# Linear attention over 16 images of 256 x 64 x 64: the output bias is added by GpSimd instead of ScalarE

## Chip, core and metric

One Trainium2 chip (trn2), one core of it. The metric is device microseconds of one execution; lower is better.

## What is computed

```
x = x + conv(groupnorm(x))              # groupnorm: 32 groups, no affine part
# conv, with N = 64*64 positions, C = 256 channels, for each of B = 16 images:
qkv = w_qkv @ x                         # q, k, v interleaved by three
q, k = relu(q), relu(k);  v = [v, 1]    # a column of ones for the denominator
kv  = k.T @ v                           # 256 x 257
out = (q @ kv);  out = out[:, :256] / (out[:, 256:] + 1e-5)
y   = w_proj @ out.T
y   = (y - bn_mean) * bn_gamma / sqrt(bn_var + 1e-5) + bn_beta
```

The constant part of the last line, beta - mean * scale per channel, is the bias that this case is about: it is one vector of 256 numbers, held as `obias` (128 partitions x 2 halves of the channels), and is added to x ahead of the final sum.

## The kernel before

Everything is fp32 in and out; matmuls are done with pairs of f16 tiles (a high and a low half of each operand, three products per pair). An image is eight chunks of 512 positions; there are 128 chunks, numbered g. The program is software-pipelined over **slots** s of two **halves** each (half u = 2s + i, i = 0 or 1). In a half of the steady part TensorE does, in this order, the keys of one unit (256 positions: `keys`, L837 to L839), the sums k.T @ x of the unit before (`sums`, L856 to L858), the queries of a unit ten slots older (`queries`, L880 to L882) and one output tile of 128 channels x 512 positions of a chunk twelve slots older (`outputs`, L907 to L909). Once in eight slots `product` (L922 to L924) multiplies the sums of an image with the projection.

The other engines feed it, each in a fixed order written out by hand:

- **ScalarE** (`act`): `k_hi` (L458) rounds the keys to f16, `cast_hi` (L452) makes the high half of a chunk of normalised x, `q_relu` (L470) applies relu to the queries and sums them up, `q_hi` (L479) scales and rounds them. `add_bias` (L460 to L465) adds `obias` to the raw x of a chunk in place, in `xs`: two ACTIVATE instructions of 128 x 512, one for each half of the channels, each of which counts up `s_xb`. It runs in the second half (i = 1) of a slot, between `k_hi` or the split and `q_relu`.
- **GpSimd** (`pool`): `normalise(g)` (L389, two TENSOR_SCALAR of 128 x 512 into `xn`), then `split_lo(g)` (L395), which waits for the cast of ScalarE and writes xn minus its high half, the low half. Once an image `queries_weights` (L404, L409) follows.
- **VectorE** (`dve`): `denominators` (L679 and the reciprocal L682) between `q_relu` and `q_hi`; `finish` (L705), which waits for the output tile and for `s_xb`, and writes x + bias + scale * y into `xs`; `k_lo` (L674), `q_lo` (L688); `channel_stats` (L622); and once an image three stages of group statistics: the second begins at L650 and runs over L651, L652, L653, L656, L658, L660, the third ends with the signal `s_norm` that lets GpSimd normalise the next image. `sums_out` (L710 to L724) reads the sums of an image, and TensorE's first `sums` of the next image waits for its last instruction, L724.
- **SyncE**: all large transfers: loads, stores (after `finish`), and the transposes of x, q and weights by DMA (`turn_x`, `turn_q`).

Which chunk gets its bias in which slot stands in a table, `bias_at`. From slot 10 on, slots with s mod 8 = 1 or 4 take two chunks, those with 2, 3, 5 and 6 take one, and those with 0 and 7 none:

```
bias_at[slot] = range(due, min(due + (2 if slot % NCH in (1, 4) else 1), NC))
```

`finish` of chunk g comes twelve to thirteen slots after its keys; an assertion under the table keeps the biases at least one slot ahead of it. The slot in which ScalarE casts chunk g is slot g - 1, so GpSimd's `split_lo(g)` falls in slot g - 1 too. Chunk, image and slot numbers below count from 0.

Of the kernel before, what the change touches and what calls it, by code (L numbers as in the profile page):

```python
# [7 lines left out]
ALU = mybir.AluOpType  # L8
ACT = mybir.ActivationFunctionType
# [10 lines left out]
def attention_program(nc, x, w_qkv, w_proj, gamma, beta, bn_mean, bn_var, out):  # L20
    B, C, HH, WW = x.shape
    N = HH * WW
    H = C // P
# [13 lines left out]
    NC = NCH * B  # L37
    QLAG = NCH + 2
    OLAG = NCH + 4
    LEAD = NCH + 3  # L40
    XR = 3 * NCH
# [8 lines left out]
    BIASES = NCH + 2  # L50
    bias_at = {}
# [49 lines left out]
    with ctx:  # L101
        def sb(name, shape, dt=F32):
            return ctx.enter_context(nc.sbuf_tensor(name, shape, dt))

        def sem(name):
            return ctx.enter_context(nc.semaphore(name))

        xs = sb("xs", [P, XR, H, CH])
# [46 lines left out]
        obias = sb("obias", [P, H])  # L155
# [24 lines left out]
        def ps_k(unit):  # L180
            return ps[:, 2 + unit % (KR if unit < WIDE else 2), :].rearrange("p (n c) -> p n c", n=2)
# [20 lines left out]
        def ps_two(bank):  # L202
            return ps[:, bank, :].rearrange("p (g c) -> p g c", g=H)
# [20 lines left out]
        s_consts = sem("s_consts")  # L224
# [10 lines left out]
        s_xhi = sem("s_xhi")  # L235
        s_xlo = sem("s_xlo")
        s_xt = [sem(f"s_xt{k}") for k in range(2)]
        s_k = sem("s_k")
        s_khi = sem("s_khi")
        s_klo = sem("s_klo")  # L240
# [24 lines left out]
        s_xb = sem("s_xb")  # L265
# [8 lines left out]
        def split_count(g, i=1, n=1):  # L274
            if g < 2:
                return 1 + [step[0::2] for step in steps].index((g, (2 * i + n + 1) * P if g == i == 0 else (i + 1) * CH // 2))
            return g + 1 + len(steps) - 2
# [3 lines left out]
        def weights_behind(b):  # L281
            return NCH * (b + 1) + 1
# [89 lines left out]
        @block.gpsimd  # L372
        def _(pool):
            nc.gpsimd.memset(ident[:, :], 0.0).then_inc(s_id, 1)
            pool.wait_ge(s_id, 1)
            nc.gpsimd.affine_select(out=ident[:, :], in_=ident[:, :], compare_op=ALU.not_equal, fill=1.0,
                                    base=0, pattern=[[-1, P]], channel_multiplier=1).then_inc(s_id, 1)
            pool.wait_ge(s_wthi, 1)
            pool.wait_ge(s_wk32, 1)
            nc.gpsimd.tensor_tensor(wkl[:, :, :], wk32[:, :, :], wkh[:, :, :], ALU.subtract).then_inc(s_wtlo, 1)  # L380

            def normalise(g, at=slice(0, CH)):
                b = g // NCH
                pool.wait_ge(s_norm, b + 1)
                pool.wait_ge(s_xlo, split_count(g - 1) if g > 1 else split_count(1, 0))
                if b > 1 and g - 1 == weights_behind(b - 1):
                    pool.wait_ge(s_wqlo, H * b)
                for h in range(H):
                    nc.gpsimd.tensor_scalar(xn[:, h, at], xs[:, g % XR, h, at], gneg[:, b % 2, h:h + 1],  # L389
                                            grstd[:, b % 2, h:h + 1], ALU.add, ALU.mult).then_inc(s_xn, 1)  # L390

            def split_lo(g, i=1, at=slice(0, CH)):
                pool.wait_ge(s_xn, H * split_count(g, i))
                pool.wait_ge(s_xhi, split_count(g, i))
                nc.gpsimd.tensor_tensor(xsp[:, g % SR, :, 1, at], xn[:, :, at], xsp[:, g % SR, :, 0, at],  # L395
                                        ALU.subtract).then_inc(s_xlo, 1)

            def queries_weights(b):
                g = weights_behind(b)
                product = xn[:, 0, :].rearrange("p (h c) -> p h c", h=H)  # L400
                pool.wait_ge(s_ksr, b + 1)
                pool.wait_ge(s_xlo, split_count(min(g, NC - 1)))
                for h in range(H):
                    nc.gpsimd.tensor_scalar(product[:, h, :], wnq[:, h, :], ksr[:, h:h + 1], None, ALU.mult  # L404
                                            ).then_inc(s_wqf, 1)
                for h in range(H):
                    pool.wait_ge(s_wqf, H * (b - 1) + h + 1)
                    pool.wait_ge(s_wqhi, H * b + h + 1)
                    nc.gpsimd.tensor_tensor(bx[:, 1, 1, :, h, :], product[:, h, :].rearrange("p (i c) -> p i c", i=H),  # L409
                                            bx[:, 1, 0, :, h, :], ALU.subtract).then_inc(s_wqlo, 1)  # L410

            normalise(1, slice(CH // 2, CH))
            split_lo(1, 1, slice(CH // 2, CH))
            for g in range(2, NC):
                normalise(g)
                split_lo(g)
                if g >= 2 * NCH and g == weights_behind(g // NCH - 1):
                    queries_weights(g // NCH - 1)
            queries_weights(B - 1)

        @block.scalar
        def _(act):
            A = nc.scalar
# [30 lines left out]
            def k_hi(u):  # L454
                act.wait_ge(s_k, u + 1)
                if u >= KR:
                    act.wait_ge(s_sum, u - KR + 1)
                A.activation(khi[:, u % KR], ps_k(u), ACT.Relu).then_inc(s_khi, 1)  # L458

            def add_bias(g):  # L460
                act.wait_ge(s_xlo, split_count(g))
                act.wait_ge(s_xhi, split_count(g))
                for h in range(H):
                    A.activation(xs[:, g % XR, h, :], xs[:, g % XR, h, :], ACT.Identity,  # L464
                                 bias=obias[:, h:h + 1], scale=1.0).then_inc(s_xb, 1)  # L465

            def q_relu(u):
                act.wait_ge(s_q, u + 1)
# [38 lines left out]
            for s in range(NC + OLAG):  # L507
                for i in range(2):
                    u = 2 * s + i
                    uq = 2 * (s - QLAG) + i  # L510
                    if u > 2 * NC and uq < 2 * NC:
                        q_relu(uq)
                    if 0 <= uq - 1 < 2 * NC:
                        q_hi(uq - 1)
                    if u < 2 * NC:
                        k_hi(u)
                    if u in split_at:
                        if u < CASTS:
                            split_hi(split_at[u])
                        else:  # L520
                            cast_hi(split_at[u])
                    if u == 2 * NCH + 1 or (s > NCH and s % NCH == 0 and s <= NC and i == 0):
                        sums_out(s // NCH - 1)
                        queries_weights(s // NCH - 1)
                    if s == 1 and i == 0:
                        act.wait_ge(s_wt, 3)
                        A.activation(pvt[:, 0], ps_two(7), ACT.Copy, scale=SPLIT).then_inc(s_wthi, 1)
                    if i == 1:
                        if s == BIASES:
                            act.wait_ge(s_consts, 1)  # L530
                        for g in bias_at.get(s, ()):
                            add_bias(g)
                    if i == 1 and s == NCH - 3:
                        act.wait_ge(s_bnv, 1)
                        A.activation(bs[:, 1, :], bs[:, 0, :], ACT.Sqrt).then_inc(s_bnsqrt, 1)
                        group_std(1)
                    if i == 1 and s > NCH and s % NCH == NCH - 2 and s + 2 < NC:
                        group_std(s // NCH + 1)
                    if s > 2 and s % NCH == 2 and s <= NC + 2 and i == 0:
                        product_hi(s // NCH - 1)  # L540
                    if 0 <= uq < 2 * NC and u <= 2 * NC:
                        q_relu(uq)

        @block.vector
        def _(dve):
# [3 lines left out]
            def step(ins):  # L549
                set_up[0] += 1  # L550
                ins.then_inc(s_set, 1)
                dve.wait_ge(s_set, set_up[0])
# [47 lines left out]
            def vectors():  # L600
                dve.wait_ge(s_bnsqrt, 1)
                step(V.reciprocal(bs[:, 2, :], bs[:, 1, :]))
                newton(V, step, bs[:, 2, :], bs[:, 0, :], bs[:, 3, :], bs[:, 4, :], bs[:, 5, :])
                step(V.tensor_tensor(bs[:, 6, :], bs[:, 5, :], bn[:, 0, :], ALU.mult))
                step(V.tensor_tensor(bs[:, 7, :], bs[:, 6, :], bn[:, 2, :], ALU.mult))
                step(V.tensor_tensor(obias[:, :], bn[:, 1, :], bs[:, 7, :], ALU.subtract))
                step(V.tensor_scalar(oscale[:, :], bs[:, 6, :], 1.0 / LIFT, None, ALU.mult))
                step(V.tensor_tensor(oscale[:, :], oscale[:, :], pmax[:, :], ALU.mult))

# [379 lines left out]
```

## Time and profile before

| what | value |
|---|---|
| median of 3 runs | 1403.05 us (1402.25 to 1403.34) |
| the profiled execution: its time | 1404.91 us |
| its span in the trace | 1403.1 us |
| TensorE busy | 1373.4 us, 98% |
| VectorE busy | 967.9 us, 69% |
| ScalarE busy | 887.1 us, 63% |
| GpSimd busy | 509.2 us, 36% |
| mean granted TensorE clock | 0.998 |

The page gives busy time as a share of the span. A TensorE that is busy for 98% of it leaves little to win, so the questions of such a profile are where its few idle microseconds lie, and how late each engine that feeds it is against the moment when TensorE wants its result. Those are read from the timeline: one line for each instruction, start and duration in us, and in brackets the idle time before it with what ended it.

### The profile page before, as it was taken

What the parts mean: (1) busy time and instruction counts of PE and PEld (TensorE: products, weight loads), DVE (VectorE), ACT (ScalarE), POOL (GpSimd) and SP (SyncE); (2) the same over time, 40 slices, a digit from 0 to 9 for tenths busy, and PEclk for the clock granted to TensorE, in tenths of its full rate; (3) what the DMA queues carried; (4) which work ended last, traced back from release to release, by engine and by line L of the source; (5) the groups of instructions that cost most, each with busy time, mean ns of one, the idle gap of its engine ahead of it and who ended that gap; (6) DMA issues with size and microseconds to landing.
All of it is one profiled execution on the core that took longest, in us unless ns stands there. A gap on an engine that the chain in (4) does not pass through costs nothing.

```text
span 1403.1 us, 29801 instructions
## 1 busy us (share of the span) xinstructions
PE 1373.4 (98%) x10971; PEld 1076.5 (77%) x10971; DVE 967.9 (69%) x2229; ACT 887.1 (63%) x2301; POOL 509.2 (36%) x448
## 2 busy tenths in 40 slices
PE   4999999999999999999999999999999999999998
PEld 3887777777777777777777777777777777777764
DVE  7867767676676766767677676767767677664565
ACT  3466665656666666665666666566666666666674
POOL 2643434334243333533333343342433334343100
PEclk9999999999999999999999999999999999999999
DMA  9888989989899998999989899899999989887668
GB/s 274 189 153 170 222 210 200 206 186 230 198 203 211 198 213 190 211 210 195 215 189 226 197 208 203 195 220 196 201 217 192 222 192 219 187 169 150 134 166 210
DMA packets 641969, 279.85 MB, mean 199 GB/s; under 512 B 575136, under 2 KB 576416, under 8 KB 641824
## 3 DMA queue, kind: packets, MB, share of 16 engines
q1 hardware_dynamic: 640736, 277.94, 90.1%
q8 instruction: 87, 1.43, 0.4%
q14 instruction: 58, 0.48, 0.1%
q10 hardware_dynamic: 1088, 0.00, 0.1%
HBM read 68.16 MB, written 67.11 MB: 96 GB/s over the span
## 4 chain that ended last, share of the span: by engine, by line
PE 86%; ACT 2%; DMA 1%; DVE 0%; issue 0%; ACTq 0%; DVEq 0%
PE ps L907 7%; PE ps L909 7%; PE ps L908 7%; PE ps L880 7%; PE ps L882 7%; PE ps L881 7%; PE ps L856 7%; PE ps L857 7%; PE ps L858 7%; PE ps L837 7%; PE ps L839 7%; PE ps L838 7%; DMA xsp<-late 1%; ACT xs L464 1%; ACT late L479 1%; ACT ps L470 0%
## 5 line engine op out<-in xcount | busy, mean ns | idle before, releaser
L395 POOL TENSOR_TENSOR xsp<-xn,xsp 128x1024 f16<-128x1024 f32 (+1 forms) x127 | 269.0, 2118 | 663.2 <-ACT xsp L452 623.7
L479 ACT ACTIVATE late<-ps,rden 128x256 f16<-128x256 f32 x512 | 214.4, 470 | 269.3 <-DVE rden L682 266.2
L674 DVE SCALAR_TENSOR_TENSOR klo<-ps,khi 128x512 f16<-128x512 f32 x256 | 177.0, 691 | 217.6 <-ACT khi L458 217.2
L856 PE MATMUL ps<-xt,khi 128*128 128x257 f16 x1024 | 279.7, 273 | 3.4 <-DMA xt<-xsp 2.1
L837 PE MATMUL ps<-wkh,xsp 128*128 128x256 f16 x1024 | 280.0, 273 | 0.7 <-DVE xsp L752 0.7
L838 PE MATMUL ps<-wkl,xsp 128*128 128x256 f16 x1024 | 280.0, 273 | 0.0
L858 PE MATMUL ps<-xt,klo 128*128 128x257 f16 x1024 | 279.8, 273 | 0.0
L839 PE MATMUL ps<-wkh,xsp 128*128 128x256 f16 x1024 | 279.8, 273 | 0.0
L857 PE MATMUL ps<-xt,khi 128*128 128x256 f16 x1024 | 279.3, 273 | 0.0
L880 PE MATMUL ps<-by,xsp 128*128 128x256 f16 x1024 | 279.1, 273 | 0.1
L881 PE MATMUL ps<-by,xsp 128*128 128x256 f16 x1024 | 279.1, 273 | 0.0
L882 PE MATMUL ps<-by,xsp 128*128 128x256 f16 x1024 | 279.1, 273 | 0.0
L470 ACT ACTIVATE ps<-ps 128x256 f32<-128x256 f32 x512 | 192.2, 376 | 111.5 <-PE ps L882 111.5
L389 POOL TENSOR_SCALAR xn<-xs,gneg,grstd 128x512 f32<-128x512 f32 (+1 forms) x254 | 192.1, 765 | 137.5 <-DVEq L668 98.3
L688 DVE SCALAR_TENSOR_TENSOR late<-ps,rden,late 128x256 f16<-128x256 f32 x512 | 222.0, 475 | 7.9 <-ACT late L479 7.8
L679 DVE TENSOR_SCALAR lifted<-den,deps 128x2 f32<-128x2 f32 x256 | 101.6, 397 | 134.7 <-ACT ps L470 130.1
L705 DVE SCALAR_TENSOR_TENSOR xs<-ps,oscale,xs 128x512 f32<-128x512 f32 x255 | 190.8, 749 | 5.2 <-PE ps L909 5.2
L907 PE MATMUL ps<-late,mt 128*128 128x512 f16 x480 | 181.9, 379 | 1.5 <-DMA late<-late 1.5
L458 ACT ACTIVATE khi<-ps 128x512 f16<-128x512 f32 x256 | 152.7, 597 | 48.2 <-PE ps L839 46.9
L908 PE MATMUL ps<-late,mt 128*128 128x512 f16 x480 | 181.9, 379 | 0.0
L909 PE MATMUL ps<-late,mt 128*128 128x512 f16 x480 | 181.9, 379 | 0.0
L464 ACT ACTIVATE xs<-xs,obias 128x512 f32<-128x512 f32 x256 | 166.9, 719 | 0.0
(120 smaller groups left out, 1850.1 us busy)
## 6 DMA issues: line engine op xcount, KB each, us to landing
xs<-in_x SPq DMA_DIRECT2D x128, 512.0 KB, 4.2
out<-xs SPq DMA_DIRECT2D x127, 512.0 KB, 3.3
xt<-xsp SPq DMA_TRANSPOSE x256, 3.4
late<-late SPq DMA_TRANSPOSE x120, 4.6
late<-in_L_conv_w_qkv SPq DMA_DIRECT2D x3, 256.0 KB, 9.9
late<-in_L_conv_w_proj SPq DMA_DIRECT2D x1, 256.0 KB, 11.1
by<-bx SPq DMA_TRANSPOSE x16, 4.6
out<-xs SPq DMA_DIRECT2D x1, 256.0 KB, 2.5
```

What stands on the lines that cost most here:

```text
L837: T.matmul(k_out, x_hi[:, h, at], wkh[:, h, :], start=(h == 0), stop=False)
L838: T.matmul(k_out, x_hi[:, h, at], wkl[:, h, :], start=False, stop=False)
L839: last = T.matmul(k_out, x_lo[:, h, at], wkh[:, h, :], start=False, stop=(h == H - 1))
L856: T.matmul(ps_sum(h), kh, ones, start=(first and n == 0), stop=False)
L857: T.matmul(ps_sum(h)[:, 0:C], kh, lo, start=False, stop=False)
L858: last = T.matmul(ps_sum(h), kl, ones, start=False, stop=(final and n == 1))
L880: T.matmul(q_out, x_hi[:, h, at], wq[:, 0, h, :], start=(h == 0), stop=False)
L881: T.matmul(q_out, x_hi[:, h, at], wq[:, 1, h, :], start=False, stop=False)
L882: last = T.matmul(q_out, x_lo[:, h, at], wq[:, 0, h, :], start=False, stop=(h == H - 1))
L907: T.matmul(ps[:, 6 + i, :], mt[:, b % 2, h, 0, at], q_high, start=(h == 0), stop=False)
L908: T.matmul(ps[:, 6 + i, :], mt[:, b % 2, h, 0, at], q_low, start=False, stop=False)
L909: last = T.matmul(ps[:, 6 + i, :], mt[:, b % 2, h, 1, at], q_high, start=False, stop=(h == H - 1))
```

## The change

`add_bias` moves from ScalarE's program into GpSimd's. The operation becomes a TENSOR_SCALAR with one operation (add, no second one) of 128 x 512, in place, two for each chunk. The table `bias_at` stays. GpSimd takes the biases of slot g - 1 right behind `split_lo(g)`, and the ones of slots 127 to 139 after its loop, behind `queries_weights` of the last image. A new semaphore, `s_obias`, is set by VectorE once the bias vector exists, and GpSimd waits for it once, at chunk 11. `finish` waits for `s_xb` as it did.

```diff
@@ gpsimd
+            def add_bias(g):
+                pool.wait_ge(s_xlo, split_count(g))
+                pool.wait_ge(s_xhi, split_count(g))
+                for h in range(H):
+                    nc.gpsimd.tensor_scalar(xs[:, g % XR, h, :], xs[:, g % XR, h, :], obias[:, h:h + 1], None,
+                                            ALU.add).then_inc(s_xb, 1)
...
                 split_lo(g)
                 if g >= 2 * NCH and g == weights_behind(g // NCH - 1):
                     queries_weights(g // NCH - 1)
+                if g == BIASES + 1:
+                    pool.wait_ge(s_obias, 1)
+                for chunk in bias_at.get(g - 1, ()):
+                    add_bias(chunk)
             queries_weights(B - 1)
+            for slot in range(NC - 1, NC + OLAG):
+                for chunk in bias_at.get(slot, ()):
+                    add_bias(chunk)
@@ scalar
-            def add_bias(g):
-                act.wait_ge(s_xlo, split_count(g))
-                act.wait_ge(s_xhi, split_count(g))
-                for h in range(H):
-                    A.activation(xs[:, g % XR, h, :], xs[:, g % XR, h, :], ACT.Identity,
-                                 bias=obias[:, h:h + 1], scale=1.0).then_inc(s_xb, 1)
...
-                    if i == 1:
-                        if s == BIASES:
-                            act.wait_ge(s_consts, 1)
-                        for g in bias_at.get(s, ()):
-                            add_bias(g)
@@ vector
                 step(V.tensor_tensor(obias[:, :], bn[:, 1, :], bs[:, 7, :], ALU.subtract))
+                dve.sem_inc(s_obias, 1)
```

What this does to the order of the instructions, at the three places that matter. First GpSimd in the last image's stretch of the loop, where before it alternated between `xn` (normalise) and `xsp` (low half); `xs<-xs,obias` is the bias. Before:

```order
L404 TENSOR_SCALAR xn<-wnq,ksr 128x256 x2
L409 TENSOR_TENSOR bx<-xn,bx 128x2x128 x2
L389 TENSOR_SCALAR xn<-xs,gneg,grstd 128x512 x2
L395 TENSOR_TENSOR xsp<-xn,xsp 128x2x512
L389 TENSOR_SCALAR xn<-xs,gneg,grstd 128x512 x2
L395 TENSOR_TENSOR xsp<-xn,xsp 128x2x512
```

and of the change:

```order
L412 TENSOR_SCALAR xn<-wnq,ksr 128x256 x2
L417 TENSOR_TENSOR bx<-xn,bx 128x2x128 x2
L390 TENSOR_SCALAR xn<-xs,gneg,grstd 128x512 x2
L396 TENSOR_TENSOR xsp<-xn,xsp 128x2x512
L403 TENSOR_SCALAR xs<-xs,obias 128x512 x4
L390 TENSOR_SCALAR xn<-xs,gneg,grstd 128x512 x2
L396 TENSOR_TENSOR xsp<-xn,xsp 128x2x512
L403 TENSOR_SCALAR xs<-xs,obias 128x512 x2
```

So two or four adds now stand between a low half and the next chunk's normalising. Second, the end of GpSimd's program, which before stopped with L409:

```order
L396 TENSOR_TENSOR xsp<-xn,xsp 128x2x512
L403 TENSOR_SCALAR xs<-xs,obias 128x512 x2
L412 TENSOR_SCALAR xn<-wnq,ksr 128x256 x2
L417 TENSOR_TENSOR bx<-xn,bx 128x2x128 x2
L403 TENSOR_SCALAR xs<-xs,obias 128x512 x20
```

The last twenty adds follow one another with no wait that is still open. Third, the end of ScalarE's program, `ps,den` being `q_relu` and `late` being `q_hi`. Before:

```order
L470 ACTIVATE ps,den<-ps 128x256 x2
L479 ACTIVATE late<-ps,rden 128x2x128 x2
L464 ACTIVATE xs<-xs,obias 128x512 x4
L479 ACTIVATE late<-ps,rden 128x2x128 x2
L101 UNCONDITIONAL_BRANCH
```

and of the change:

```order
L487 ACTIVATE late<-ps,rden 128x2x128 x2
L478 ACTIVATE ps,den<-ps 128x256 x2
L487 ACTIVATE late<-ps,rden 128x2x128 x4
L101 UNCONDITIONAL_BRANCH
```

The four adds ahead of the last `q_hi` are gone. The order on TensorE, VectorE and SyncE is as before.

## Rows read from the trace of the kernel before

**Rows 1.** The page: busy time, share of the span, instructions.
```profile
PE 1373.4 (98%) x10971; PEld 1076.5 (77%) x10971; DVE 967.9 (69%) x2229; ACT 887.1 (63%) x2301; POOL 509.2 (36%) x448
```

**Rows 2.** Waits of TensorE: for whom, us in total, times, longest.
```profile
PE ps L907 <- DVE xs L705: 3.6, 3, 3.1
PE ps L856 <- DMA xt<-xsp: 2.1, 1, 2.1
PE ps L907 <- DMA late<-late: 1.5, 2, 1.1
```

**Rows 3.** Groups of GpSimd: busy us, mean ns, idle before with releasers.
```profile
L389 POOL TENSOR_SCALAR xn<-xs,gneg,grstd 128x512 f32<-128x512 f32 (+1 forms) x254 | 192.1, 765 | 137.5 <-DVEq L668 98.3 <-DVE xsp L752 18.9 <-POOL xsp L395 17.4
L404 POOL TENSOR_SCALAR xn<-wnq,ksr 128x256 f32<-128x256 f32 x30 | 27.3, 918 | 20.3 <-DVE ksr L713 17.9 <-POOL xsp L395 2.5
```

**Rows 4.** Timeline of GpSimd: low halves in slots 76 and 78, weights in slot 80.
```profile
783.28 2.13 POOL L395 TENSOR_TENSOR xsp<-xn,xsp 128x1024 f16<-128x1024 f32 x1 [6.34 <-ACT xsp L452]
...
804.82 2.12 POOL L395 TENSOR_TENSOR xsp<-xn,xsp 128x1024 f16<-128x1024 f32 x1 [7.26 <-ACT xsp L452]
...
828.08 1.82 POOL L404 TENSOR_SCALAR xn<-wnq,ksr 128x256 f32<-128x256 f32 x2 [0.18 <-POOL xsp L395]
```

**Rows 5.** Timeline of ScalarE: the cast of chunk 78, in slot 77.
```profile
792.56 1.04 ACT L452 CAST xsp<-xn 128x1024 f16<-128x1024 f32 x1
```

**Rows 6.** Timeline of VectorE, slots 78 to 80, up to image 10.
```profile
805.17 1.82 DVE L650 TENSOR_TENSOR gdev<-cst_t,gexp 128x32 f32<-128x32 f32 x1
807.03 0.19 DVE L651 TENSOR_TENSOR gsq<-gdev 128x32 f32<-128x32 f32 x1
...
807.47 0.18 DVE L653 TENSOR_SCALAR gexp<-gsum 128x32 f32<-128x32 f32 x1
...
807.97 0.16 DVE L658 SCALAR_TENSOR_TENSOR gvar<-gback 128x2 f32<-128x2 f32 x1
...
808.24 0.23 DVE L679 TENSOR_SCALAR lifted<-den,deps 128x2 f32<-128x2 f32 x1
...
827.06 0.88 DVE L724 SCALAR_TENSOR_TENSOR bx<-ps,rks,bx 128x256 f16<-128x256 f32 x2 [0.59 <-ACT bx L490]
828.99 0.48 DVE L679 TENSOR_SCALAR lifted<-den,deps 128x2 f32<-128x2 f32 x1 [1.05 <-ACT ps L470]
```

**Rows 7.** Timeline of TensorE: first sums of images 7 and 10.
```profile
573.44 0.27 PE L856 MATMUL ps<-xt,khi 128*128 128x257 f16 x1
...
828.49 0.27 PE L856 MATMUL ps<-xt,khi 128*128 128x257 f16 x1
```

**Rows 8.** Timeline of VectorE: the same two instructions, ahead of image 7.
```profile
550.12 2.12 DVE L650 TENSOR_TENSOR gdev<-cst_t,gexp 128x32 f32<-128x32 f32 x1
...
572.30 0.87 DVE L724 SCALAR_TENSOR_TENSOR bx<-ps,rks,bx 128x256 f16<-128x256 f32 x2 [0.59 <-ACT bx L490]
```

**Rows 9.** Timeline of ScalarE near the end: two groups of four adds.
```profile
1344.16 2.55 ACT L464 ACTIVATE xs<-xs,obias 128x512 f32<-128x512 f32 x4
...
1385.34 2.55 ACT L464 ACTIVATE xs<-xs,obias 128x512 f32<-128x512 f32 x4
```

**Rows 10.** Timeline of TensorE near the end.
```profile
1344.99 0.27 PE L882 MATMUL ps<-by,xsp 128*128 128x256 f16 x1
...
1353.44 0.39 PE L907 MATMUL ps<-late,mt 128*128 128x512 f16 x1 [1.07 <-DMA late<-late]
...
1390.33 0.38 PE L907 MATMUL ps<-xsp,mt 128*128 128x512 f16 x1 [3.07 <-DVE xs L705]
```

**Rows 11.** Timeline of VectorE near the end: two `q_lo`.
```profile
1348.25 0.88 DVE L688 SCALAR_TENSOR_TENSOR late<-ps,rden,late 128x256 f16<-128x256 f32 x2 [0.29 <-ACT late L479]
...
1388.65 0.88 DVE L688 SCALAR_TENSOR_TENSOR late<-ps,rden,late 128x256 f16<-128x256 f32 x2 [1.80 <-ACT late L479]
```

**Rows 12.** Two stretches: busy us of each engine, granted TensorE clock, DMA share.
```profile
32.00:34.00 2.00, 2.00 (x13) 1.73 (x11) 1.97 (x4) 0.00 (x0) 2.00 (x1) 0.56 1.02 193
1390.00:1394.00 4.00, 3.67 (x10) 1.40 (x11) 1.59 (x3) 0.00 (x0) 0.00 (x0) 0.59 0.92 218
```

More of the change, by code:

```diff
@@ L237, in attention_program @@
         s_xt = [sem(f"s_xt{k}") for k in range(2)]
+        s_obias = sem("s_obias")
         s_k = sem("s_k")
```

## The prediction

> **What bounds the kernel now.** I read the page first: TensorE is busy for 98% of the span and GpSimd for 36% [rows 1], so the moved work has room where it goes, and the engine that it leaves does not set the pace. Then TensorE's waits: outside the first 40 us it waits only in a few places, 3.6 us for VectorE's `finish` and 1.5 us for a transpose [rows 2], nearly all of it behind 1345 us, where keys and sums are over and the small engines set the pace. So the change can do two things: win back part of these 5.1 us at the end, or make something late in the steady part, where TensorE now hardly waits at all. For the second the timelines of GpSimd and VectorE matter [rows 4, 6], read for one question: what does a VectorE instruction do when a GpSimd instruction is under way?
>
> **What goes from ScalarE.** 256 adds leave it, four of them taking 2.55 us [rows 9]. In the steady part ScalarE waits for others on either side of them, so that gives nothing. At the end it gives twice.
> - The adds at 1344.16 end at 1346.71, though the queries that ScalarE takes next were done at 1344.99 + 0.27 = 1345.26 [rows 9, 10]. The `q_lo` at 1348.25 [rows 11] comes up to 1.4 us earlier, its transpose too, and the 1.07 us that the output at 1353.44 waits for that transpose [rows 10] go. Gain 1.07 us.
> - The adds at 1385.34 stand ahead of the last `q_hi`. VectorE waits 1.80 us for that [rows 11], then does `q_lo`, then the `finish` for which TensorE waits until 1390.33 [rows 10]. Gain 1.8 us.
>
> Together 2.87 us, less a little for hand-overs: 2.8 us. What remains idle there is 3.6 + 1.5 - 2.8 = 2.3 us, and I expect most of it in one piece of some 1.8 us ahead of the last outputs. Such a piece may cost more than itself: after the wait of 3.07 us the granted clock was 0.59 over 4 us, and after the one of 2.1 us at the start it was 0.56 over 2 us [rows 2, 12], both the 1.2 GHz level for most of the stretch. 4 x (1 - 0.59) = 1.6 us would be won if the shorter wait leaves the clock up. As the nearest row, 2.1 us, was followed by a low clock, I leave the 1.6 us out of the sum and keep them as the lower end.
>
> **What comes to GpSimd: the price of one add.** No row shows a one-operation TENSOR_SCALAR of 512 elements. The two-operation one takes 765 ns; the one-operation one (L404) takes 918 ns for only 256 elements [rows 3]. So the bounds are 0.77 us and 2 x 0.918 = 1.84 us. I take 1.1 to 1.5 us, nearer to L404, which is the same form of instruction. 256 of them are 280 to 380 us, beside 509 us of work now [rows 1]; GpSimd stays under 65%.
>
> Queued behind the adds is the next chunk's normalising, and ScalarE's cast waits for that. The tightest place is a slot with two chunks. After slot 76's low half (783.28 + 2.13 = 785.41) four adds and two normalising instructions (2 x 0.765 = 1.53) must be over by the cast at 792.56 [rows 4, 5]: 785.41 + 4d + 1.53 < 792.56 gives d < **1.40 us**. Below that nothing is late; at 1.5 us the cast comes 0.4 us late, at 1.84 us 1.7 us late. The biases themselves are due at least a slot later, and a slot is (804.82 - 783.28) / 2 = 10.8 us long [rows 4], against 4 x 1.84 = 7.4 us for four adds, so `finish` does not wait for them. The single wait for `s_obias` costs nothing: ScalarE needed the same vector in the same slot 10.
>
> **What VectorE pays.** The profile shows that some of its instructions stand still while GpSimd works. L650, two inputs of 32 elements, takes 1.82 us, while L651, the same operation on the same size, takes 0.19: it begins at 805.17 and ends at 806.99, where GpSimd's low half ends at 804.82 + 2.12 = 806.94 [rows 4, 6]. Now an add begins just there, at 806.94, and a second behind it, across L651, L653, L658 and L679 [rows 6]. That chain has little slack. It has no idle time that could absorb a delay down to L724, which ends at 827.94, and TensorE reads its result at 828.49 [rows 6, 7]: 0.55 us to spare. Image 7 shows it. Its pattern is that of image 10, 828.49 - 573.44 = 255.05 us earlier. L650 ended at 552.24 there where 806.99 - 255.05 = 551.94 was due, 0.30 us late, and L724 at 573.17 where 572.89 was due, 0.28 us late [rows 6 to 8]; all of the delay had arrived, and 0.27 us was left. So each of the 14 images from 2 to 15 costs (delay - 0.55) us, if that is positive.
>
> How long does an add keep VectorE out? From below: the L679 at 828.99 begins as the second L404 does (828.08 + 0.91) and takes 0.48 us, 0.25 longer than the free 0.23, although that L404 runs on for 0.91 [rows 4, 6]. A one-operation instruction seems to hold VectorE off for a fraction of its time, about 0.25 us for 256 elements, 0.5 us for 512. Then one or two meetings make a delay of 0 to 0.65 us, and the cost is 0 to 0.1 us an image, up to 1.4 us in all. From above: held to its end. I take the lower one, since it comes from the same form of instruction; it is 0 in the sum.
>
> The Trainium skill says otherwise (SBUF — State Buffer, section Who interferes with whom): a VectorE instruction with two SBUF inputs or in a two-port mode and a GpSimd instruction exclude each other for the whole instruction. L650 agrees (1.82 us), the L679 at 828.99 does not. What that would make of the time is rival A.
>
> **Sum.** 1404.91 - 2.8 + 0 = 1402.1 us against the profiled execution, whose time is 1.9 us above the median; from the median, 1403.05 - 2.8 = **1400.2 us**. The likeliest case's own range is 1398.6 (clock up) to 1401.7 (1.4 us lost in the middle). A measurement of this kernel can tell about 0.2% (2.8 us) from no change, so this forecast lies on the edge of faster.
>
> **Rivals.**
> - **A, slower: VectorE is kept out to the end of each add.** L651 may slip in; L653 waits for the end of the first add and L658 for the second's. With d = 1.14 us the second ends at 809.22, and L658 (ending 808.13 now) is about 1.1 us late; 1.1 - 0.55 = 0.55 us, x 14 = 8 us, so 1400.2 + 8 = 1408. With d = 1.5 us the second ends at 809.94, 1.8 us late, and the late cast adds 0.4: 2.2 - 0.55 = 1.7 us, x 14 = 23 us, so 1423. It decides once the delay of this chain passes 0.55 us. For it: L650. Against it: the L679 in L404. Chance 0.22.
> - **B, no change: the gain at the end is lost again.** GpSimd's last twenty adds run without a gap from about 1337 to 1360 or 1367 us, and each L679 in that stretch can lose up to 0.5 us or more, which takes back the 1.07 us; and the last piece may hang on the transposes and stores of the last chunks instead of `q_hi`. Then 1 to 2 us are won or none: about 1402. Chance 0.20.
> - **C, slow adds alone** (1.84 us): 1.7 us of late cast is more than 0.55 even with short blocking; (1.7 - 0.55) x 14 = 16 us, so 1416. For it: L404's 918 ns. Against it: part of those is surely a fixed start, which does not double. Chance 0.08.
>
> **Chances.** Forecast 0.50, of it 0.40 below 1400.24 (faster by over 0.2%) and 0.10 above; B 0.20, within 0.2%; A 0.22 and C 0.08, slower. So faster 0.40, the same 0.30, slower 0.30. The range of 8 in 10 goes from 1398.0, the case with the clock up, to 1420.0, which takes in A with cheap adds and C and leaves out A with dear ones. Most of its width belongs to the slower cases.
>
> **What would show it.** Right: the TENSOR_SCALAR of the bias takes 1.1 to 1.5 us; TensorE has no new waits between 150 and 1340 us; the wait at 1353 is gone and the one at 1390 is under 2.2 us; L651 to L660 lose under 0.6 us an image. Wrong: `sums` waits for VectorE (the successor of L724, or `k_lo`) once an image, by 0.5 us or more; L653 or L658 takes about as long as the rest of an add; a cast waits for GpSimd behind every slot with two chunks; or the last outputs still wait 3 us. The forecast falls if an add costs over 1.4 us or holds VectorE off to its end.

## The result: slower, and the profile after

The changed kernel takes **1409.87 us** (median of 5, 1409.17 to 1411.64); the kernel before, beside it, 1403.34 us. The ratio is 1.0049, with a 95% interval of 1.0038 to 1.0060: 0.5% slower, well outside the 0.2% that can be told from no change. The prediction said 1400.2 us. The time lies in its range, on the other side of its forecast.

The page after, in the columns of [rows 1]: busy time, share of the span (1407.4 us, 1403.1 before), instructions.

```profile
PE 1371.3 (97%) x10971; PEld 1074.2 (76%) x10971; DVE 1001.5 (71%) x2229; ACT 733.7 (52%) x2045; POOL 902.4 (64%) x704
```

ScalarE lost 153 us of work and GpSimd got 393 us. The number to stop at is VectorE's: not one of its instructions was added, moved or taken away, and it is busy 33.6 us longer.

The group of the adds (busy us, mean ns of one, idle before them), which [rows 3] could not hold:

```profile
L403 POOL TENSOR_SCALAR xs<-xs,obias 128x512 f32<-128x512 f32 x256 | 395.8, 1560 | 0.0
```

The waits after, as in [rows 2]: who waits for whom, us in total, times, longest. After the change L860 is the first line of `sums`, L911 of `outputs`, L728 the last of `sums_out`, L709 `finish`.

```profile
PE ps L860 <- DVE bx L728: 7.9, 13, 1.0
PE ps L911 <- DVE xs L709: 1.5, 1, 1.5
PE ps L911 <- DMA late<-late: 0.4, 1, 0.4
...
ACT xsp L467 <- POOL xn L390: 25.8, 28, 1.5
```

The first row is the loss. Before, it stood there with one wait, at the first sums of image 2:

```profile
PE ps L856 <- DVE bx L724: 1.0, 1, 1.0
```

In the other images TensorE reached these sums some 0.55 us after VectorE was done; now it waits there, once an image. The second and third row are what is left of the 5.1 us at the end: the gain came too.

**Where the time went, in the two profiled executions.** The last matmul of `sums` starts at 1333.04 us before and at 1340.13 after, 7.1 us later: the middle lost 10.0 us, while the start happened to be 2.9 us shorter. Of these the first weights, which landed sooner, make 1.2 us; the rest is the clock, which stood at 0.57 over 32 to 36 us in the profiled execution before (4 x (1 - 0.57) = 1.7 us) and at 1.00 after. Both differ from execution to execution and are no part of the change. From that matmul to the end of the span it is 1403.1 - 1333.04 = 70.06 us before and 1407.4 - 1340.13 = 67.27 after: the end won 2.8 us. The medians fit: 10.0 - 2.8 = 7.2 us, and 6.5 were measured, where executions of one kernel differ by over 2 us. The 10.0 us, from the first sums of one image to those of the next, are 0.68 us in ten of the images, 1.25 in image 9, 0.97 in image 14 and 0.95 in image 2. Image 15 lost nothing. Why images 9 and 14 lost more than the others wasn't found out.

**One image, instruction by instruction.** Timeline of VectorE after, at the place of [rows 6] (start, us, engine, line, operation). The lines are those of before plus 4: L650 is now L654, L679 is L683, L724 is L728.

```profile
808.66 1.83 DVE L654 TENSOR_TENSOR gdev<-cst_t,gexp 128x32 f32<-128x32 f32 x1
810.53 0.63 DVE L655 TENSOR_TENSOR gsq<-gdev 128x32 f32<-128x32 f32 x1
811.19 0.19 DVE L656 TENSOR_REDUCE gsum<-gsq 128x4 f32<-128x32 f32 x1
811.41 0.61 DVE L657 TENSOR_SCALAR gexp<-gsum 128x32 f32<-128x32 f32 x1
812.06 0.25 DVE L660 STREAM_TRANSPOSE gback<-gexp 128x64 f32<-128x64 f32 x1
812.34 0.33 DVE L662 SCALAR_TENSOR_TENSOR gvar<-gback 128x2 f32<-128x2 f32 x1
...
831.62 0.88 DVE L728 SCALAR_TENSOR_TENSOR bx<-ps,rks,bx 128x256 f16<-128x256 f32 x2 [0.59 <-ACT bx L498]
```

GpSimd in the same stretch, low half and two adds:

```profile
808.32 2.13 POOL L396 TENSOR_TENSOR xsp<-xn,xsp 128x1024 f16<-128x1024 f32 x1 [3.94 <-ACT xsp L467]
810.43 3.10 POOL L403 TENSOR_SCALAR xs<-xs,obias 128x512 f32<-128x512 f32 x2
```

And what TensorE makes of it, the first sums of image 10, which had no bracket in [rows 7]:

```profile
831.77 0.27 PE L843 MATMUL ps<-wkh,xsp 128*128 128x256 f16 x1
832.55 0.28 PE L860 MATMUL ps<-xt,khi 128*128 128x257 f16 x1 [0.52 <-DVE bx L728]
```

The bracket counts from the end of the matmul before. Such matmuls otherwise start 0.11 us apart, and these two 832.55 - 831.77 = 0.78, so 0.67 us are lost at this place.

Read the second column against [rows 6]. L655 takes 0.63 us for 0.19, L657 0.61 for 0.18, L662 0.33 for 0.16: 0.44 + 0.43 + 0.17 = 1.04 us. Each lies in an add: the first add runs from 810.43 to 811.98, the second to 813.53, and the three begin 0.10 us and 0.98 us into the first and 0.36 us into the second. Where they end matters as much: L655 at 811.16, 0.73 us into the first add, and L662 at 812.67, 0.69 us into the second, but L657 at 812.02, 0.04 us behind the end of the first add. So two of the three were let go in the middle of an add, and one was held to its end. L656 and L660, a TENSOR_REDUCE and a STREAM_TRANSPOSE, lose nothing; the last section shows that these kinds never do, so they say nothing of where an add holds the others. From the start of L655 to that of L728 it is 831.62 - 810.53 = 21.09 us, against 827.06 - 807.03 = 20.03 before: 1.06 us, so nothing was absorbed on the way. 1.06 less the slack of 0.55 and plus the 0.05 us of a hand-over is 0.56; some 0.1 us more had come in ahead of this chain. Together 0.67 us in this image.

**The end.** The stretch of [rows 12] and the one behind it, after (busy us of each engine, then the granted clock as the third number from the right):

```profile
1390.00:1394.00 4.00, 2.58 (x12) 0.98 (x10) 3.32 (x9) 2.32 (x8) 0.00 (x0) 1.00 0.80 172
1394.00:1398.00 4.00, 3.88 (x18) 1.79 (x19) 2.13 (x3) 0.00 (x0) 0.00 (x0) 1.00 1.06 240
```

TensorE waits 1.54 us here, not 3.07, and its clock stays at the upper level of 2.4 GHz, where it was 0.59 of it over 4 us before. From the last matmul of `sums` to the end of its last matmul TensorE needs 61.93 us after and 66.92 before: 5.0 us less, not 2.8. But 2.2 us are given back behind it. SyncE's own rows, after:

```profile
1393.34 3.31 SPq L326 DMA_TRANSPOSE xsp<-late  x1
1396.75 6.29 SPq L310 DMA_DIRECT2D out<-xs  x3
1403.08 0.46 SPq L301 DMA_DIRECT2D out<-xs  x1
1403.60 1.51 SPq L304 DMA_DIRECT2D out<-xs  x2
```

TensorE is done at 1402.06 us, and the last stores are issued from 1403.08 on, each of the three ahead of them having waited for the landing of the one before. From TensorE's end to the end of the span it is 5.34 us; before, it was 3.14 (both to about 0.05 us, since the span is printed to 0.1).

### The profile page after: what moved, and what is told of

Read it like the earlier page. It is cut to its first block and busy times, and to the rows that moved or that the text cites. A ratio compares the mean times of both kernels' runs of the same rounds, so it can differ in the third digit from the quotient of the medians.

```text
span 1407.4 us, 29802 instructions
## 1 busy us (share of the span) xinstructions
PE 1371.3 (97%) x10971; PEld 1074.2 (76%) x10971; DVE 1001.5 (71%) x2229; ACT 733.7 (52%) x2045; POOL 902.4 (64%) x704
## 5 line engine op out<-in xcount | busy, mean ns | idle before, releaser
L403 POOL TENSOR_SCALAR xs<-xs,obias 128x512 f32<-128x512 f32 x256 | 395.8, 1560 | 0.0
L860 PE MATMUL ps<-xt,khi 128*128 128x257 f16 x1024 | 279.7, 273 | 11.0 <-DVE bx L728 7.9
L683 DVE TENSOR_SCALAR lifted<-den,deps 128x2 f32<-128x2 f32 x256 | 123.3, 482 | 114.9 <-ACT ps L478 109.3
L709 DVE SCALAR_TENSOR_TENSOR xs<-ps,oscale,xs 128x512 f32<-128x512 f32 x255 | 190.8, 749 | 4.2 <-PE ps L913 3.5
L911 PE MATMUL ps<-late,mt 128*128 128x512 f16 x480 | 181.9, 379 | 0.4 <-DMA late<-late 0.4
```

Source lines behind the costliest of these rows:

```text
L403: nc.gpsimd.tensor_scalar(xs[:, g % XR, h, :], xs[:, g % XR, h, :], obias[:, h:h + 1], None, ALU.add).then_inc(s_xb, 1)
L860: T.matmul(ps_sum(h), kh, ones, start=(first and n == 0), stop=False)
```

## The experiments

Theory **M** is what the rows above say: adds standing right behind the low half of slot 78 (and of the same slot of each image) meet three instructions of a chain of VectorE that has 0.55 us of slack. Rival **C** puts the loss on the late casts (28 of them, 25.8 us, from the slots with four adds), as the prediction's threshold of 1.40 us would have it. Rival **F** says that any work of GpSimd beside VectorE costs, wherever it stands. The kernel before was timed beside each: it took 1403.4 us (first four), 1403.24 (next four) and 1403.6 (last two). Edits are against the changed kernel unless it is said otherwise.

**One slot's adds moved by one slot.** Slot 8k + 6, where the chain lies, gets no adds; 8k + 7 gets them.

```
-        if slot % NCH not in (0, NCH - 1):
+        if slot % NCH not in (0, NCH - 2):
```

> The chunk that gets its bias in slots 8k+6 gets it in slots 8k+7 instead; still one-operation adds of 1.56 us behind the low half. Theory M (VectorE's second stage of group statistics meets two adds, is 1.04 us late through L651, L653 and L658, and only 0.55 us of that is slack): those three take 0.19, 0.18 and 0.16 us again, the delay at L724 falls to about 0.1 us, TensorE's wait once an image is gone, and the time is 1400 to 1402 us. Rival C (the adds of 1.56 us make ScalarE's cast late behind slots with two chunks): those slots are as they were, so the waits stay and the time is about 1409.9. Rival F (any GpSimd work beside VectorE costs): 1409.9 as well.

Measured: 1400.49 us, ratio 0.9981 (0.9972 to 0.9990). The same number of adds, of the same length, and nearly all of the middle's loss is gone. The waits in its profile:

```profile
ACT xsp L467 <- POOL xn L390: 26.2, 28, 1.5
...
PE ps L860 <- DVE bx L728: 1.4, 2, 1.2
```

All 28 late casts are still there; TensorE waits for L728 twice instead of 13 times (one of the two is the wait of before). C can't explain that, nor can F: GpSimd's work is the same. What is left of the slack is 0.22 us. The middle still loses 0.8 us, half of it in image 9.

**The adds ahead of the low half.** In each slot they stand between normalising and the low half, where GpSimd waits for ScalarE's cast anyway.

```
 normalise(g + 1)
+for chunk in bias_at.get(g - 1, ()):
+    add_bias(chunk)
 split_lo(g)
-for chunk in bias_at.get(g - 1, ()):
-    add_bias(chunk)
```

> The adds of a slot stand ahead of its low half (behind normalise), in the time in which GpSimd waits for the cast anyway. M: nothing of GpSimd runs beside L651 to L660, no wait of TensorE once an image, 1400 to 1402 us. C: casts are on time as well, so 1400 to 1402 too, but in slots 8k+1 the low half comes up to 2.6 us late (idle there 3.6 us, four adds 6.2 us); were that what counts, TensorE would wait for the low half once an image. F: the same GpSimd work, 1409.9.

Measured: 1400.01 us, 0.9976 (0.9967 to 0.9985): the prediction's number, but for another kernel than the one that it was about. VectorE at the same place:

```profile
802.34 1.83 DVE L654 TENSOR_TENSOR gdev<-cst_t,gexp 128x32 f32<-128x32 f32 x1
804.21 0.19 DVE L655 TENSOR_TENSOR gsq<-gdev 128x32 f32<-128x32 f32 x1
804.43 0.19 DVE L656 TENSOR_REDUCE gsum<-gsq 128x4 f32<-128x32 f32 x1
804.65 0.18 DVE L657 TENSOR_SCALAR gexp<-gsum 128x32 f32<-128x32 f32 x1
...
824.24 0.88 DVE L728 SCALAR_TENSOR_TENSOR bx<-ps,rks,bx 128x256 f16<-128x256 f32 x2 [0.59 <-ACT bx L498]
...
825.67 0.27 PE L860 MATMUL ps<-xt,khi 128*128 128x257 f16 x1
```

The three are back to 0.19, 0.18 and 0.16 us, and 825.67 - (824.24 + 0.88) = 0.55 us of slack are back as well.

**A cheaper form of the same add.** A second operation, times 1.0, at the place of the change.

```
-obias[:, h:h + 1], None, ALU.add)
+obias[:, h:h + 1], 1.0, ALU.add, ALU.mult)
```

> The add becomes a two-operation TENSOR_SCALAR (add the bias, times 1.0) in the place where the change has it. If the two-operation form is the quick one whatever its second operand, an add takes about 0.77 us instead of 1.56, and all casts are on time. C: 1400 to 1402. M: two adds still run beside the second stage until about 1.5 us behind the low half; L651 waits for the end of the first and L653 for that of the second, a delay of 0.6 to 0.9 us instead of 1.15, so TensorE loses 0.1 to 0.4 us an image: 1402 to 1406. F: half of the loss, about 1405.

Measured: 1408.6 us, 1.0038 (1.0025 to 1.0052). The add is cheap indeed, and still the kernel is slow, in another place:

```profile
L403 POOL TENSOR_SCALAR xs<-xs,obias 128x512 f32<-128x512 f32 x256 | 173.1, 692 | 0.0
```

In the middle most images take 85.2 us, 0.19 more than before, and images 9 and 14 take 0.76 and 0.48 more: 3.2 us in all, so most of the loss there is gone. At the end something came that nobody had expected. VectorE:

```profile
1342.62 0.46 DVE L683 TENSOR_SCALAR lifted<-den,deps 128x2 f32<-128x2 f32 x1 [0.34 <-ACT ps L478]
...
1345.22 0.51 DVE L683 TENSOR_SCALAR lifted<-den,deps 128x2 f32<-128x2 f32 x1 [0.34 <-ACT ps L478]
...
1347.83 4.58 DVE L683 TENSOR_SCALAR lifted<-den,deps 128x2 f32<-128x2 f32 x1 [0.34 <-ACT ps L478]
```

GpSimd's last twenty adds run in one piece from 1338.99 to 1352.39 us, and the third L683 ends at 1352.41. The first two rows are instructions that got in between two adds; this one did not until the last add was over. TensorE's outputs wait 3.7 us for the transpose behind it. That gave theory **S**: two-operation adds without a gap can starve VectorE, that is, keep one of its instructions out add after add.

**Only the adds at the end on GpSimd.** The kernel before, with ScalarE adding up to slot 126 and GpSimd the last ten chunks, behind all its other work.

```
+pool.wait_ge(s_obias, 1)
+for slot in range(NC - 1, NC + OLAG):
+    for g in bias_at.get(slot, ()):
...
-for g in bias_at.get(s, ()):
+for g in bias_at.get(s, ()) if s < NC - 1 else ():
```

> The kernel before, except that the last ten chunks (slots 129 on) get their bias from GpSimd, behind its loop. The steady part is as before. The prediction's sum for the end: the wait of 1.07 us is gone and the one of 3.07 falls by 1.8, so 1403.3 - 2.8 = 1400.5 us, or 1398.9 if the clock stays up. If the end does not gain from ScalarE's relief, 1403.3.

Measured: 1400.17 us, 0.9980 (0.9971 to 0.9990): 3.2 us faster than before. The whole gain is the end's, and the prediction's first step stands.

**S, in the place without meetings.** The two-operation form, ahead of the low half.

```
 for chunk in bias_at.get(g - 1, ()):     # ahead of split_lo(g), as above
-    ... obias[:, h:h + 1], None, ALU.add)
+    ... obias[:, h:h + 1], 1.0, ALU.add, ALU.mult)
```

> Both edits of the two runs before: two-operation adds, placed ahead of the low half. M: no loss in the steady part. For the end there are two theories. S (twenty two-operation adds without a gap can keep a VectorE instruction out until the last of them has ended; in the run with two-operation adds one L683 stood still for 4.58 us and an output of TensorE waited 3.70 us for a transpose behind it): the same happens here, since the end of GpSimd's program is the same, so about 1403 to 1405 us. N (that long stall was a chance event): 1400 us, as with one-operation adds ahead of the low half.

Measured: 1405.14 us, 1.0013 (1.0004 to 1.0021), 5.1 us over the one-operation form in the same place. The piece of adds and the instruction that it starves:

```profile
1334.08 13.36 POOL L403 TENSOR_SCALAR xs<-xs,obias 128x512 f32<-128x512 f32 x20
```

```profile
1342.92 4.55 DVE L683 TENSOR_SCALAR lifted<-den,deps 128x2 f32<-128x2 f32 x1 [0.34 <-ACT ps L478]
```

The adds end at 1347.45 us, the starved one at 1347.47. In this profile the middle loses nothing, and the end is 5.0 us longer than with one-operation adds in the same place, so the loss is the end's, as S has it. About 1.6 us of it are a low clock behind the wait of 3.7 us (last section).

**S, with only the last twenty adds in the slow form.** The kernel of the third experiment, one-operation adds behind the loop.

```
-        add_bias(chunk)
+        add_bias(chunk, last=True)        # None, ALU.add: the one-operation form
```

> Two-operation adds in the loop, behind the low half, but one-operation adds for the last twenty, behind the loop. S: no L683 near the end takes over 0.7 us and the wait of 3.7 us is gone, so 1408.6 - 4 to 5 = about 1404 us, of which 14 x 0.19 = 2.7 us above the best are the steady part's (0.68 us of delay against 0.55 of slack, and 0.05 for the hand-over). N: the same 1408.6 us, if something else in the kernel with two-operation adds costs the 5 us.

Measured: 1403.19 us, 0.9999 (0.9990 to 1.0008), 5.4 us less than the third experiment. Making the last twenty adds each 0.87 us longer made the kernel 5.4 us faster. In the two profiled executions the end is 3.5 us shorter and the middle 0.4; the profiled execution of the third experiment was, at 1406.98 us, the fastest of its five, 1.6 us below their median, and had no low clock behind its wait of 3.7 us. No L683 (L687 in this kernel) beside the last adds takes over 0.76 us (the expectation had 0.7). S holds. What is left over the 1400.5 us that were to be had in this order is the middle's: 2.8 us in the profile, 0.17 in ten of the images, 0.73 in image 9 and 0.45 in image 14.

**No slot with four adds.** One chunk in each of the eight slots, behind the low half.

```
-        if slot % NCH not in (0, NCH - 1):
-            bias_at[slot] = range(due, min(due + (2 if slot % NCH in (1, 4) else 1), NC))
+        bias_at[slot] = range(due, min(due + 1, NC))
```

> One-operation adds behind the low half, as in the change, but one chunk in each of the eight slots of a round: no slot has four adds, so no cast waits for GpSimd, while slots 8k+6 keep their two adds beside the second stage. M: VectorE's delay through L651, L653 and L658 stays 1.04 us of the 1.15, TensorE waits about 0.4 to 0.5 us once an image, 1407 to 1410 us. C (late casts are what costs): the waits go, 1400 to 1402 us. The adds now in slots 8k+7 and 8k may add a little to either.

Measured: 1410.36 us, 1.0051 (1.0039 to 1.0064), as slow as the change.

```profile
PE ps L859 <- DVE bx L727: 8.4, 13, 1.2
...
ACT xsp L466 <- POOL xn L389: 0.6, 1, 0.6
```

The late casts are gone, all but one, and TensorE waits as before. VectorE's three instructions take 0.62, 0.61 and 0.32 us. So C falls from both sides: late casts without the loss (first experiment), the loss without late casts (here).

**Only the last two chunks.** The kernel before, with just the four adds ahead of the last `q_hi` on GpSimd.

```
+LAST_BIAS = max(slot for slot in bias_at if len(bias_at[slot]))
...
-for g in bias_at.get(s, ()):
+for g in bias_at.get(s, ()) if s < LAST_BIAS else ():
```

> The kernel before, except that GpSimd adds the bias of the last two chunks alone (four adds). The prediction took 1.8 us of the 2.8 at the end from these four: TensorE's wait of 3.07 us falls by 1.8 or less, the one of 1.07 us stays, the clock does not drop, and the time is 1401.5 us. If the gain of the end comes from the earlier adds, the wait stays near 3 us and the time is 1403.3.

Measured: 1403.04 us, 0.9999 (0.9990 to 1.0008): the 1.5 us expected are not there. Its profile says where they went. The wait at the last outputs is 1.40 us instead of 3.07, the clock stays up, and TensorE's part behind the last `sums` is 63.61 us, 3.3 shorter than before; but from TensorE's end to the end of the span it is now 5.79 us instead of 3.14. The three chained stores began at 1390.64 us and ran 6.27 us, and the last ones came at 1396.97 us, 1.56 after TensorE's end at 1395.41. This gave theory **T**: at the end the stores, one behind the other, set the time.

**T, tested.** The version with the adds ahead of the low half, in which the stores of the last four chunks don't wait for the store before them.

```
-                if g:
+                if 0 < g < NC - 4:
                     sp.wait_ge(s_store, 16 * g)
```

> The adds one-operation ahead of the low half (as in the run before with them there, 1400.0 us, output sums over 2.2 us earlier than its last stores show), and the stores of the last four chunks no longer wait for the store before them to land. Theory T (in the changed kernel part of the gain at the end is given back because SyncE issues the last stores one after another, each behind the landing of the one before: 6.3 us for three, and the last ones 1.3 us after the last sum instead of with it): about 1398 us, 1.3 to 2.2 us below that kernel, and the stretch from TensorE's last matmul to the span's end falls from 5.3 us to 3.1 to 4. Rival (the stores are limited by the DMA engines themselves, which move the last 1.5 MB no faster when they overlap): 1400.0 us and the stretch stays 5.3 us.

Measured: **1397.46 us**, 0.9964 (0.9951 to 0.9976), the fastest of all. SyncE's rows:

```profile
1389.40 4.01 SPq L310 DMA_DIRECT2D out<-xs  x3
1394.34 0.34 SPq L301 DMA_DIRECT2D out<-xs  x1
1394.83 0.89 SPq L304 DMA_DIRECT2D out<-xs  x2
```

The last ones are now issued as TensorE ends, at 1394.83 us, and 2.97 us later all is over.

**The same edit in the kernel before.**

> The kernel before, with only the waits of the last four chunks' stores for the store before taken away. Theory T (the last stores are late only once the finishes come faster): no change, 1403.2 us within 0.5, since there each store's chunk was finished after the store before it had landed. Rival (the chained stores cost in the kernel before too): 1 to 2 us less.

Measured: 1402.99 us, 0.9997 (0.9988 to 1.0006): no gain, as T expected. The chained stores cost only once the finishes come faster.

The end of each profiled execution in one table (us). The first column is worked out as the start of the last `sums` matmul (of its first line, L856 before) to the end of the last matmul, the second, good to about 0.05 us, as from there to the end of the span:

```
                                     TensorE   behind it   together
before                                66.92      3.14       70.06
the change                            61.93      5.34       67.27
adds moved by a slot                  61.83      5.23       67.06
adds ahead of the low half            61.84      5.25       67.09
two-operation, behind                 65.25      5.28       70.53
two-operation, ahead                  66.87      5.26       72.13
two-operation, last 20 one-operation  61.80      5.22       67.02
one chunk in each slot                61.83      5.34       67.17
last ten chunks only                  61.84      5.23       67.07
last two chunks only                  63.61      5.79       69.40
ahead of the low half, stores free    61.86      2.97       64.83
before, stores free                   66.99      2.95       69.94
```

The middle is seen in it by what is missing: the change and its neighbour with the adds a slot later have the same end, and are 9.4 us apart.

## Why the prediction was wrong

**What bounds the kernel.** Right: TensorE, with no idle time in the middle; and right that the question was what VectorE does while GpSimd works. It overlooked the wait of 0.98 us at the first sums of image 2, which stood there before.

**What goes from ScalarE, 2.8 us.** Right in size: 2.8 us in the change, 3.2 in the version that moves nothing else. It is made up otherwise. The waits shrank as worked out (from 5.1 us to 1.5, 0.4 and 0.4: 2.8 us), and the clock stayed up (1.6 us), which the prediction kept as its lower end because the nearest row, a wait of 2.1 us, had been followed by a low clock; the wait that was left was 1.54 us. These make 4.4 of the 5.0 us by which TensorE's part got shorter (where the other 0.6 came from wasn't traced), and the chained stores, of which the step knew nothing, took back 2.2.

**The price of an add, 1.1 to 1.5 us.** Off: 1.56 us, outside the 1.1 to 1.5 that were taken, inside the bounds of 0.77 and 1.84. That is past the threshold of 1.40 us, and the late casts came as worked out: 0.43 us in the slot of [rows 5], where 4 x (1.56 - 1.40) = 0.6 was due. They cost little, as two runs show: with all of them left the middle lost 0.8 us, without them the loss stayed.

**The slack and its owner.** Right for most images: 0.55 us, L724, and the cost (delay - 0.55). Wrong for the two at the ends of the row. Image 2 had 0.06 us of slack before, and its loss came by another path, a wait of 0.86 us for `k_lo`. Image 15 had 1.19 us:

```profile
1251.50 0.88 DVE L724 SCALAR_TENSOR_TENSOR bx<-ps,rks,bx 128x256 f16<-128x256 f32 x2 [0.59 <-ACT bx L490]
...
1253.57 0.27 PE L856 MATMUL ps<-xt,khi 128*128 128x257 f16 x1
```

After the change its L655, L657 and L662 were as late as in the other images, and TensorE did not wait. So 13 images lost time, not 14.

**How long an add holds VectorE: here it failed.** The step took the meeting of an L679 with a 256-element instruction, 0.25 us, doubled it to 0.5 us for 512 elements, counted one or two meetings and a delay of 0 to 0.65 us, and wrote 0 in the sum. The hold of the first meeting was sized right (0.44 us). What it missed is that an add holds VectorE a second time, from about 0.9 us after its start to its end, where L653 meets it (0.43 us), and that L658 meets the first hold of the second add (0.17 us). Three meetings and 1.04 us, not one or two and 0.65 at most. With the 1.15 us or so that were measured (1.04 in the three, the rest ahead of and between them) the prediction's own formula gives (1.15 - 0.55) x 14 = 8.4 us, and 1400.2 + 8.4 = 1408.6, against the 1409.87 that were measured. The 10.0 us of the trace are more because images 2, 9 and 14 lost more than the formula says; image 15 lost less. What made the step fragile could have been seen: the delay sat just at the slack, its upper end 0.1 us beyond it, and each 0.1 us beyond was worth 1.4 us. The value taken was the lower one on the strength of a single row; the forecast should have been the sum over both.

**Rival A** said that the side would turn once the delay passes 0.55 us, and gave 1408 us. The turning point was good. The mechanism was right for one of its two meetings: L653, now L657, did wait for the end of the first add. L658, now L662, did not wait for the end of the second, which came 0.86 us later, and L651, now L655, which was to slip in, lost 0.44 us. That its 1408 us lie near the measured time is luck: they go with an add of 1.14 us. With the 1.56 that were measured the second add ends at 806.94 + 3.12 = 810.06, L658 is 1.93 us late, and (1.93 - 0.55) x 14 = 19 us would have been lost. The rule of the Trainium skill that stood beside the rival (SBUF — State Buffer, section Who interferes with whom), exclusion for the whole instruction, agrees with L654 under GpSimd's two-input low half (1.83 us, ending at 810.49 where the low half ends at 810.45), and disagrees with L655 and L662, both with two inputs in SBUF, under a one-operation add: they end 0.83 and 0.86 us ahead of the add's end. **Rival C** (slow adds) falls with the late casts. **Rival B** is where the store chain belongs, and the end did lose part of what it won, but not all.

**What would show it.** The prediction's list of signs for being wrong has "`sums` waits for VectorE (the successor of L724) once an image, by 0.5 us or more": that is the row that came.

## What to carry to other kernels

Moving work to an idle engine is not priced by that engine's idle time. GpSimd had 64% to spare and VectorE, whose work the change left as it was, was busy 33.6 us longer; ask which instructions of the neighbour lie under the moved ones, and how much slack their chain has. If the delay worked out is near the slack, put the work where the neighbour's chain isn't, before asking how big the delay is: the kernel with the same 256 adds took 9.9 us longer with them behind the low half than ahead of it. And when an end gets shorter, look at what comes after it: here the stores became the bound at once, and one wait less was worth 2.2 us more.

## What the runs showed of the hardware

**A one-operation add of GpSimd holds VectorE twice.** In the changed kernel I took the VectorE instructions of 2 or 32 elements a partition that are a TENSOR_TENSOR, TENSOR_SCALAR or SCALAR_TENSOR_TENSOR (L655, L657, L662, L664 and L683) and begin inside an add. I sorted them by how long the add had been running, and compared each with its free duration:

```
begins after         loses        ends after the     how many
the add's start                   add's start
0.1 us               0.4 us       0.70 to 0.73 us    17
0.3 to 0.4           0.1 to 0.2   0.69 to 0.71       29
0.5 to 0.8           nothing                         30
0.9 to 1.0           0.3 to 0.5   1.58 to 1.60       18 of 19
1.1                  0.2 to 0.3   1.58 to 1.59       16
```

An add takes 1.56 us. So what begins early in it ends at about 0.7 us, and what begins from about 0.9 us on ends 0.02 to 0.04 us behind the end of the add: the second hold lasts to the end. Between the two there is an open stretch. The one exception is an L662 that began at 1.03 us and lost nothing. Why there are two holds wasn't found out.

**Not every VectorE instruction is held.** The TENSOR_REDUCE L656, the STREAM_TRANSPOSE L660 and the RECIPROCAL L686 lost nothing in any of the 158 cases that begin inside an add of the changed kernel, 121 of them in the first 0.1 us or at 1.07 us, where the others are held.

**A second operation makes GpSimd's add faster.** `add` alone takes 1560 ns for 512 fp32 elements, `add` and `mult` by 1.0 takes 692 ns. For 256 elements the one-operation form with another source takes 918 ns [rows 3].

**Back-to-back two-operation adds can starve VectorE.** Both kernels with such a piece of adds at the end show one instruction of two elements a partition that took over 4.5 us instead of 0.22 and ended 0.02 us after the piece. The L683s ahead of it in the same piece took 0.36 to 0.51 us, so it is not every one; what decides wasn't tried. In the one-operation form the same twenty adds starved none: the longest L683 beside them takes 0.67 us in the changed kernel.

**The clock does not follow the length of a wait alone.** The last wait of about 1.5 us left the granted clock at 1.00 (2.4 GHz) in each of the nine profiled executions that had it; the one of 3.07 us before was followed by 0.59 over 4 us, partly the 1.2 GHz level. The wait of 2.1 us at the first sums, from which the prediction took its nearest row, stands in all twelve profiles. In three of them the clock fell behind it (0.57 to 0.59 over 4 us), in nine, the changed kernel among them, it stayed at 1.00. So that row could not have told what a wait of 1.8 us would do. The starved VectorE gave two kernels the same wait of 3.70 us, and they differ. The 4 us from its end on, first with the adds behind the low half, then with them ahead of it:

```profile
1358.00:1362.00 4.00, 4.00 (x32) 2.97 (x31) 1.14 (x3) 1.48 (x7) 0.00 (x0) 1.00 0.96 208
```

```profile
1353.00:1357.00 4.00, 4.00 (x19) 2.42 (x18) 0.75 (x1) 0.00 (x0) 0.00 (x0) 0.59 0.98 213
```

TensorE was busy for 0.30 us in the 4 us ahead of either. The 1.6 us between their rows in the table of the ends (65.25 and 66.87) are 4 x (1 - 0.59) = 1.64. Why one fell and the other didn't stays open.
